# Attention units: projections one or two units ahead in one run, PV in one run, and the key sums of both rounds added on TensorE

### What does this kernel compute?

```python
# layer norms of x and of the context, then per head
q = lat @ Wq;  k, v = split(ctx @ Wkv);  k = apply_rope(k, cos, sin)
attn = softmax(clip(q @ k.T * 64**-0.5, -11, 11))
x = x + (attn @ v) @ Wo + bo
# then
x = x + moe(layernorm(x))      # top 2 of 8 experts, gelu
```

### Which lines change?

- Slot n projects values of unit n+1 (as before), and queries and keys of unit n+2 (before, n+1), in one run after the second round of scores. Values and keys now share banks 6 and 7, queries and PV bank 4. Each waits for the other's readers.
- PV of unit n-1 runs as one piece between the two rounds of scores; before, its second half came after the query projection.
- `add_rounds` is gone: POOL writes both rounds' sums and TensorE adds them up, with eight products a unit instead of four.
- ScalarE and VectorE take their work in a new order, and the turned rows and the router use other banks.

```diff
@@ -240,12 +239,12 @@
-        PV_B, SUM_B, KEY_P, QUERY_B, VALUE_B = 4, 5, 3, 6, (7, 6)
-        FIRST_QUERY_B, FIRST_VALUE_B = 5, (2, 3)
-        TURN_B = (5, 5, 5, 7, 7)
+        PV_B, SUM_B, KEY_P, QUERY_B, VALUE_B = 4, 5, 3, 4, (6, 7)
+        FIRST_QUERY_B, FIRST_VALUE_B = (5, 4), (2, 3)
+        TURN_B = (4, 5, 5, 4, 4)
         SPREAD_B, SPREAD_LAST_B = (5, 5, 5, 5), (5, 2, 3, 5)
         COMB_B, UP_B, RESULT_B, TURNED_B = (1, 4), (6, 7), (0, 5), (2, 2, 3)
-        ROUTE_B = (7, 3)
+        ROUTE_B = (4, 3)
...
@@ -399,8 +397,9 @@
             def queries(n, to=QUERY_B):
                 b, g = divmod(n, G)
-                if n:
-                    pe.wait_ge(k_taken, n + 1)
+                if g == 0:
+                    pe.wait_ge(split_done, b + 1)
+                after(pe, pv_taken, n - 2)
                 for half in range(2):
                     at = (2 * g + half) * P
                     ins = three(bank(to)[:, half * NQ:(half + 1) * NQ], w_split[:, WQ_HI + at:WQ_HI + at + P],
...
@@ -410,8 +409,8 @@
             def values(n, half, to=VALUE_B):
                 b, g = divmod(n, G)
                 w = GH * DH
-                if half and n:
-                    pe.wait_ge(q_done, n + 1)
+                if n:
+                    pe.wait_ge(k_taken, n + 1)
                 for t in range(2):
...
@@ -435,18 +434,24 @@
                                      start=(half == 0), stop=(half == 1))
                 ins.then_inc(scores_done, 1)
-            def weigh(n, pair):
+            def weigh(n):
                 pe.wait_ge(v_done, 2 * n + 2)
-                pe.wait_ge(clip_done, 4 * n + 2 + pair + 1)
-                if pair == 0:
-                    after(pe, pv_taken, n)
-                for kt in range(KT):
-                    for odd in range(2):
-                        h = 2 * pair + odd
-                        ins = mm(bank(PV_B)[DH * odd:DH * odd + DH, pair * NQ:(pair + 1) * NQ],
-                                 v_sb[:, n % 2, kt, h * DH:(h + 1) * DH], e_at(n, kt // 2)[:, h, kt % 2, :],
-                                 start=(kt == 0), stop=(kt == KT - 1))
-                ins.then_inc(pv_done, 1)
+                pe.wait_ge(q_done, min(n + 3, UNITS))
+                if n == ROUTE_UNIT[3]:
+                    pe.wait_ge(logits_taken, 1)
+                if n == UNITS - 1:
+                    pe.wait_ge(combT_done, 1)
+                after(pe, pv_taken, n)
+                for pair in range(2):
+                    pe.wait_ge(clip_done, 4 * n + 2 + pair + 1)
+                    for kt in range(KT):
+                        for odd in range(2):
+                            h = 2 * pair + odd
+                            ins = mm(bank(PV_B)[DH * odd:DH * odd + DH, pair * NQ:(pair + 1) * NQ],
+                                     v_sb[:, n % 2, kt, h * DH:(h + 1) * DH], e_at(n, kt // 2)[:, h, kt % 2, :],
+                                     start=(kt == 0), stop=(kt == KT - 1))
+                    ins.then_inc(pv_done, 1)
...
@@ -455,10 +460,11 @@
                     pe.wait_ge(affine, 3)
                 if g == 0:
                     after(pe, resid_done, b)
-                pe.wait_ge(ksum_done, n + 1)
-                for j in range(GH):
-                    ins = mm(bank(SUM_B)[32 * j:32 * j + 32, 0:NQ], sel_sum[:, g, :], key_sum[:, n % 3, j, :],
-                             start=(g == 0), stop=(g == G - 1))
+                pe.wait_ge(half_done, 2 * n + 2)
+                for r in range(2):
+                    for j in range(GH):
+                        ins = mm(bank(SUM_B)[32 * j:32 * j + 32, 0:NQ], sel_sum[:, g, :], key_sum[:, n % 3, r, j, :],
+                                 start=(g == 0 and r == 0), stop=(g == G - 1 and r == 1))
                 ins.then_inc(sums_done, 1)
...
@@ -518,54 +524,45 @@
             def slot(n):
                 b, s = divmod(n, G)
-                more = n + 1 < UNITS
                 if n == 0:
                     keys(1)
                 scores(n, 0)
-                if more and n:
-                    if n == ROUTE_UNIT[3]:
-                        pe.wait_ge(hT_done, 1)
-                    keys(n + 1)
-                if s == 2 and b:
-                    spread(b - 1, 2)
-                if s == 3 and b:
-                    project(b - 1)
+                if n == 0:
+                    queries(1, FIRST_QUERY_B[1])
                 if n:
-                    weigh(n - 1, 0)
+                    weigh(n - 1)
                 if s == 1 and b:
                     spread(b - 1, 0)
                 scores(n, 1)
-                for i in range(3, len(MORE)):
+                for i in range(len(MORE)):
                     if n == TURN_UNIT[i]:
                         turn_more(i)
                 if n in ROUTE_UNIT[2:]:
-                    pe.wait_ge(k_taken, n + 2)
+                    pe.wait_ge(pv_taken, n)
                     route(0, ROUTE_UNIT.index(n) - 2)
                 if n == UNITS - 1:
-                    pe.wait_ge(v_done, 2 * UNITS)
+                    pe.wait_ge(pv_taken, n)
                     route(0, 2)
-                if more:
-                    queries(n + 1)
-                if n:
-                    weigh(n - 1, 1)
-                if s == 1 and b:
-                    spread(b - 1, 1)
+                if s in (1, 2) and b:
+                    spread(b - 1, s)
+                if s == 3 and b:
+                    project(b - 1)
+                if n + 1 < UNITS:
+                    values(n + 1, 0)
+                    values(n + 1, 1)
+                if n + 2 < UNITS:
+                    if n == 0:
+                        pe.wait_ge(q_done, 2)
+                    for i in range(len(MORE)):
+                        if n == TURN_UNIT[i] and TURN_B[i] == PV_B:
+                            pe.wait_ge(affine, i + 1)
+                    if n == ROUTE_UNIT[2]:
+                        pe.wait_ge(hT_done, 1)
+                    queries(n + 2)
+                    keys(n + 2)
                 if s == 2 and b:
                     spread(b - 1, 3)
-                if more:
-                    if n + 1 == TURN_UNIT[3] + 1 or n + 1 == TURN_UNIT[4] + 1:
-                        pe.wait_ge(affine, TURN_UNIT.index(n) + 1)
-                    if n == ROUTE_UNIT[2]:
-                        pe.wait_ge(hT_done, 1)
-                    if n == ROUTE_UNIT[3]:
-                        pe.wait_ge(logits_taken, 1)
-                    values(n + 1, 0)
-                    values(n + 1, 1)
-                if n == 1:
-                    turn_more(0)
-                    turn_more(1)
-                if n == 2:
-                    turn_more(2)
                 if s == 3:
                     sums(n - 3)
...
@@ -757,35 +753,32 @@
             def slot(n):
                 b, s = divmod(n, G)
-                more = n + 1 < UNITS
                 exps(n, 0, 0)
                 exps(n, 0, 1)
+                if n == 0:
+                    queries_out(1, FIRST_QUERY_B[1])
+                if n == UNITS - 2:
+                    route(0, 1)
                 if n in W_HI_UNIT:
                     w12_hi(W_HI_UNIT.index(n))
                 if n in SPLIT_UNIT:
                     act.wait_ge(affine, (2, 4, 5)[b])
                     latents_hi(b + 1)
                     context_hi(b + 1)
+                if n:
+                    take(n - 1)
                 exps(n, 1, 0)
+                for i in range(len(MORE)):
+                    if n == TURN_UNIT[i]:
+                        affine_more(i)
+                if n + 1 < UNITS:
+                    values_out(n + 1, 0)
+                    values_out(n + 1, 1)
                 exps(n, 1, 1)
-                if n == UNITS - 2:
-                    route(0, 1)
-                if n in TURN_UNIT[3:]:
-                    affine_more(TURN_UNIT.index(n))
+                if n + 2 < UNITS:
+                    queries_out(n + 2)
                 if n == UNITS - 1:
                     route(0, 2)
-                if more:
-                    queries_out(n + 1)
-                if n:
-                    take(n - 1)
-                if more:
-                    values_out(n + 1, 0)
-                    values_out(n + 1, 1)
-                if n == 1:
-                    affine_more(0)
-                    affine_more(1)
-                if n == 2:
-                    affine_more(2)
             def weight_hi(i):
...
@@ -917,6 +910,7 @@
             def rotate_sin(n):
                 after(dve, rope_done, n)
+                after(dve, recip_done, (n - 2) // G)
                 dve.wait_ge(k_filled, n + 1)
                 v.tensor_tensor(rope_s[:], ps[KEY_P][:, :, :],
...
@@ -1040,38 +1035,39 @@
                 more = n + 1 < UNITS
                 if s == 1 and b:
                     reciprocals(b - 1)
-                if s == 2 and b:
-                    scale(b - 1, 1)
-                if n == 0:
-                    rotate_cos(1)
```

(78 more changed lines are left out.)

### What does the profiler show before the change?

How to read it: one execution, slowest core, us unless ns; L and a number is a source line. 1 busy time by engine, 2 the same in 40 slices (tenths; PEclk the granted TensorE clock), 3 DMA queues, 4 the chain that set the end, 5 groups by cost and what they waited for, 6 DMA issues and landing times.

```text
span 308.9 us, 6268 instructions
## 1 busy us (share of the span) xinstructions
PE 286.0 (93%) x2522; PEld 209.0 (68%) x2522; DVE 233.5 (76%) x374; ACT 157.2 (51%) x224; POOL 176.5 (57%) x99
## 2 busy tenths in 40 slices
PE   5768988989999899999999999979899999989995
PEld 5657666756767587676768767657686587757773
DVE  5876969999897957499695759995886767863533
ACT  2655464464655353652554255243627362857762
POOL 2307997656556463756556375355554573867772
PEclk9999999999999999999999999999999999999999
DMA  7970000000003000000000000000000000000101
GB/s 212 346 223 1 2 0 2 3 0 2 2 0 120 18 3 0 3 11 0 2 3 0 2 0 2 2 0 2 1 2 2 0 0 0 4 0 0 36 0 34
DMA packets 7500, 8.05 MB, mean 26 GB/s; under 512 B 912, under 2 KB 6432, under 8 KB 7216
## 3 DMA queue, kind: packets, MB, share of 16 engines
q1 hardware_dynamic: 7472, 7.66, 8.0%
HBM read 7.13 MB, written 0.52 MB: 25 GB/s over the span
## 4 chain that ended last, share of the span: by engine, by line
PE 49%; DVE 22%; issue 12%; POOL 5%; ACT 5%; SPq 5%; DMA 1%; POOLq 0%; DVEq 0%; ACTq 0%
PE ps L433 11%; PE ps L446 9%; PE ps L379 6%; PE ps L381 4%; PE ps L380 4%; DVE e_buf L934 4%; PE ps L481 4%; DVE rope_s L921 3%; DVE k_rot L915 3%; ACT e_buf L730 3%; PE ps L460 2%; DVE cT_all L882 2%; SPq L357 2%; PE ps L637 2%; DVE recip L938 2%
## 5 line engine op out<-in xcount | busy, mean ns | idle before, releaser
L1199 POOL TENSOR_TENSOR half_sum<-e_buf 128x1024 f32<-128x1024 f32 x32 | 79.8, 2495 | 94.8 <-DVE e_buf L934 94.7
L730 ACT ACTIVATE e_buf<-ps 128x1024 f32<-128x1024 f32 x64 | 62.1, 1022 | 85.7 <-PE ps L433 85.7
L934 DVE TENSOR_SCALAR e_buf<-e_buf 128x1024 f32<-128x1024 f32 x64 | 49.0, 781 | 35.8 <-ACT e_buf L730 35.6
L433 PE MATMUL ps<-q_sb,k_rot 32*128 32x256 f32 x1024 | 64.3, 387 | 2.7 <-ACT e_buf L730 2.7
L446 PE MATMUL ps<-e_buf,v_sb 128*64 128x256 f32 x512 | 62.1, 385 | 0.0
L433 PEld LDWEIGHTS ps<-q_sb,k_rot 32*128 32x128 f32 x1024 | 49.3, 184 | 14.3 <-issue 7.8
L1247 POOL TENSOR_TENSOR w_split<-e_buf,w_split 128x512 fp32r<-128x512 f32 x31 | 40.0, 1298 | 17.1 <-ACT w_split L833 13.5
L446 PEld LDWEIGHTS ps<-e_buf,v_sb 128*64 128x64 f32 x512 | 34.0, 136 | 20.5 <-issue 3.8
L1204 POOL TENSOR_TENSOR key_sum<-half_sum 128x1024 f32<-128x1024 f32 x16 | 38.1, 2379 | 1.3
L1134 DVE TENSOR_TENSOR e_buf<-e_buf,ps 128x512 f32<-128x512 f32 x32 | 21.4, 684 | 18.0 <-ACT e_buf L827 15.3
L827 ACT ACTIVATE e_buf<-ps,b_sb 128x512 f32<-128x512 f32 x32 | 22.0, 687 | 12.6 <-PE ps L381 12.6
(11 more groups left out here) (118 smaller groups left out, 485.1 us busy)
## 6 DMA issues: line engine op xcount, KB each, us to landing
w_ffn_raw<-w_t SPq DMA_DIRECT2D x2, 1024.0 KB, 5.3
cT_all<-ctx_in SPq DMA_DIRECT2D x1, 768.0 KB, 8.4
e_buf<-wk SPq DMA_DIRECT2D x1, 512.0 KB, 4.3
e_buf<-wq SPq DMA_DIRECT2D x1, 512.0 KB, 5.2
e_buf<-wv SPq DMA_DIRECT2D x1, 512.0 KB, 6.4
o_sb<-consts SPq DMA_DIRECT2D x1, 512.0 KB
wo_sb<-wo SPq DMA_DIRECT2D x1, 512.0 KB
x_all<-x SPq DMA_DIRECT2D x1, 384.0 KB, 9.2
```

Of the source, the lines that this page charges most:

```text
L433: ins = mm(bank(h)[:, (kt % 2) * NQ:(kt % 2 + 1) * NQ], k_rot[rows, n % 2, half, kt * P:(kt + 1) * P], q_sb[rows, n % 2, half, :], start=( ...
L730: nc.scalar.activation(e_at(n, r)[:, 2 * i:2 * i + 2, :, :].rearrange("p h k q -> p (h k q)"), flat(ps[i][:, :, :]), ACT.Exp, scale=SCALE) ...
L934: v.tensor_scalar(e, e, E_MIN, E_MAX, ALU.max, ALU.min).then_inc(clip_done, 1)
L1199: nc.gpsimd.tensor_tensor(half_sum[:, r, :, :], e[:, :, 0, :], e[:, :, 1, :], ALU.add).then_inc(half_done, 1)
```

### How long did it take before?

| | |
|---|---|
| Time, median of 3 runs | 311.75 us (310.86 to 312.51) |
| Profiled execution | 310.69 us, span 308.9 us |
| TensorE (PE) busy | 286.0 us, 93% |
| VectorE (DVE) busy | 233.5 us, 76% |
| POOL busy | 176.5 us, 57% |
| ScalarE (ACT) busy | 157.2 us, 51% |
| POOL adding the two rounds, line 1204 | 38.1 us in 16 instructions |
| ScalarE, one exponential (line 730) and one copy of values (line 720) | mean 1022 ns and 588 ns |

### What was expected?

TensorE was taken as the bound: 4 us (waits) + 5.4 (turns) - 8 (sums) is 1.4 us gained, with smaller stalls perhaps 3 us, giving 309.0 us, range 304.5 to 314.0.

### Did it help?

Run time went up by 0.81%.

The changed kernel takes 314.21 us (median of 20 runs, 312.14 to 315.99) against 311.86 us before: ratio 1.0081, 95% interval 1.006 to 1.0103. It is slower, by about 2.5 us. The profiled execution took 315.84 us with a span of 314.0 us, 5.1 us more than the span before; it is one of the slowest of the 20, with a mean granted clock of 0.977 where most of the others have 0.983 to 0.989.

What follows compares the result with a forecast made beforehand.

Steps and rivals of the forecast that it cites:

- the waits: On TensorE, queries waiting for VectorE's key rotation (2.9 us) and the router's copy (1.2 us) both vanish: about 4 us gained.
- the shared banks: Keys wait for ScalarE's copy of values: 2.2 us against 1.5 + 0.9 us of TensorE work, nearly fitting; nothing summed.
- the doubled sums: Without POOL's addition of the two rounds, TensorE has twice as many sums: 16 x 0.5, 8 us more.
- TensorE is the bound, each of its microseconds counts: In the sixteen head units TensorE is almost always busy; other engines' work counts only where TensorE waits for it.
- Fewer turns between float32 products and projections: On TensorE, three excursions a unit become one, each about 0.18 us: 2 x 0.18 x 15, 5.4 us gained.
- half a microsecond in each unit: Way to end slower: the banks shared by values and keys cost this, 7.5 us more, giving 316 us; slower 0.28.
- smaller stalls: Stalls at the turned rows and the logits shrink, raising the gain from 1.4 us to perhaps 3 us.
- POOL's 38.1 us buy nothing directly: POOL, busy for 57% only, drops its addition of the rounds: no direct gain; VectorE may be disturbed less, unpriced.

### Why was the prediction wrong?

Forecast was 309.0 us, in a range of 304.5 to 314.0; measured were 314.2 us. Three steps of the forecast's sum failed: TensorE's granted clock, which it left out; the waits, which it took off without asking what TensorE would wait for next; and the shared banks, which it put at nothing. The clock turned the sign. In the profiled execution of the changed kernel TensorE stands still three times in the first 60 us, for 1.8, 2.3 and 3.7 us, and works on at half clock (0.50) for some microseconds after each; how much clock is lost differs from run to run. With idle products in these three stalls, and little else changed, the kernel took 310.5 us, a ratio of 0.9968 to the kernel before instead of 1.0081: the low clock costs 3.5 us. Before the change TensorE also stood still for 2.7 us near 21 us, and there the clock stayed at 1.00 in the profiled execution; so the length of a stall alone doesn't tell. The Trainium skill, "TensorE: Matmul & The Clock Gate", section "HAM oscillation — how this bites in real kernels", says that a TensorE kept waiting is throttled and begins its next work cold; the trace agrees that this is what happens after the three stalls, two of them shorter than the waits that it describes, though not after each stall of the kernel before.

Apart from the clock the change is worth little. The kernel before was not filled; its three runs on the same chip with a mean clock of 0.998 or more took 310.6 to 311.3 us, against 310.5 us for the filled one. The forecast of 309.0 us is not far from that, but by luck: it had at least 2 us too much for the waits and nothing for the banks, and against that 1.5 us too much for the doubled sums and nothing for PV in one piece.

Point by point:

- "TensorE is the bound, each of its microseconds counts": right. Leaving out the second round's products alone took 6.5 us off the changed kernel.
- The doubled sums, forecast at 8 us: they measure 0.43 us a unit, 6.9 us by the trace and 6.5 us by that run. The pitch of the products is a little denser in the longer run (1.86 us for 32 records against 1.00 us for 16).
- Fewer turns between float32 products and projections, forecast at 5.4 us, 0.36 us a unit: the three projections in one run save 0.14 us (4.10 to 3.96 us). The other 0.2 us is there, but the shared banks take it back (next point). PV in one run saves 0.15 us more, which was not forecast. Together 0.29 us in 15 units, 4.4 us, an estimate from one unit before and one after; no run tried it by itself.
- Shared banks: "that nearly fits", so nothing in the sum, with "half a microsecond in each unit" as the way to end slower. It did not fit. The keys must wait until ScalarE has copied the values out, forecast at 2.2 us against 2.4 us of values and queries on TensorE; the second copy ended 2.32 us after the values began, and values and queries in one run take only 2.25 us, because the queries lose their turn (0.90 to 0.72 us), as the forecast had worked out itself. So the weights of the keys wait for the copy, and the second key pass comes 0.23 us later than in a unit in which the copy had ended in time. The profile shows the wait in ten units: 2.3 us. It is read from the traces; no run gave the keys a bank of their own.
- "I take both waits off: about 4 us": this step failed. The wait for the key rotation (2.9 us) and for the router's copy (1.2 us) did vanish, but TensorE, ahead by a unit, now waits for what comes later: the next sequence's context (3.7 us), POOL's normalised rows (2.3 us), the residual (2.6 us). All of TensorE's waits fell by 1.9 us only, from 19.9 to 18.0, where the forecast took off these 4 us and about 1.6 us for smaller stalls, and moved into a place where the clock follows. The stalls on the key rotation did not need the new order either: with only the sums moved to TensorE, in the old order, they were gone too.
- "POOL's 38.1 us buy nothing directly": true of POOL's own time, but VectorE, which the forecast named without a price, is worth several microseconds. The sums alone, in the old order, put 6.9 us on TensorE, but the kernel rose by 3.5 us only (314.6 us), and its waits fell from 19.9 to 13.9 us. In the new order, with the rounds back on POOL, the kernel took 326.1 us: VectorE's operation on two SBUF tiles, 0.42 us alone, lasted 2.33 us while POOL added, TensorE waited three times for it (8.4 us) and then ran at half clock. Without that one operation the same kernel took 312.9 us. The Trainium skill, "GPSIMD Engine Reference", section "1. Specifications", says that GpSimd shares its SBUF interfaces with VectorE and contends with instructions that have two SBUF inputs; the trace agrees, with 2.33 against 0.42 us.

The account: 6.5 us for the sums and 3.5 us for the clock, less 4.4 us for runs in one piece (the banks' wait taken off) and 1.9 us for waits, is 3.7 us slower, where 2.5 us were measured; about 1 us is not assigned. The two halves of the change do not add up: the new order alone gave a ratio of 1.0486, the sums alone 1.0111, both 1.0081. The new order needs the sums off POOL.

### What carries over to other kernels?

A look-ahead on an engine that works in order can move its waits rather than remove them: list what the engine will wait for next, once it is earlier by one unit. Where two results share a bank, compare the time until the first is copied out with the time of the work in between as it will be after the change, not as it was. Where TensorE bounds, look at the granted clock behind every stall that a new order makes, and fill a stall that cannot be removed with idle products into a bank that is overwritten next. Before taking work off an engine that looks idle enough, or leaving it there, check which VectorE operations with two SBUF inputs run against it, above all short ones that release TensorE; one such collision stood in the trace of the kernel before.

### What did the runs show of the hardware that was not expected?

- The time of the changed kernel follows its clock: of 20 runs the one with a mean clock of 0.993 took 312.1 us and the two with 0.977 took 315.8 and 316.0 us. With the stalls filled, ten runs lay between 310.3 and 311.4 us.
- A VectorE operation of 128x256 on two SBUF tiles, 0.42 us alone, lasted until 0.28 us after the POOL addition beside it was over: 2.33 us when it began 0.29 us into the addition, 1.81 us in the kernel before, where it began 0.82 us into it. It is not a fixed factor longer. The operation before it, with one input in PSUM, kept 0.42 us.
- A weight load that waits delays more than its own pass: where the first key weights waited for ScalarE's copy, the keys began 0.12 us late, and the second key pass followed after 0.34 us instead of 0.23.
